# Two PSUM banks for the projection of the second attention, four for the turned, rounded and routed units

### What is the reference?

```python
x = x + _L0_xattn_ref(_layernorm(x), ctx_512, ...)   # latent attention, 16 heads
x = x + _L0_ffn_ref(_layernorm(x), ...)              # squared relu, 2048 wide, then a norm
x = x + _L1_xattn_ref(_layernorm(x), ctx_512, ...)   # the second attention
x = x + _L1_ffn_ref(_layernorm(x), ...)              # router, 64 experts, 4 per token

def _L1_xattn_ref(q, latent_kv, Wq, Wkv_expand, Wout):
    qp = q @ Wq.T
    k, v = jnp.split(latent_kv @ Wkv_expand.T, 2, axis=-1)
    ...
    scores = jnp.where(causal, jnp.einsum('bhqd,bhkd->bhqk', qh, kh) * inv_sqrt_d, finfo.min)
    attn = jax.nn.softmax(scores, axis=-1)
    out = jnp.einsum('bhqk,bhkd->bhqd', attn, vh)
    ...
    return out @ Wout.T

def _L1_ffn_ref(x, w_router, ...):
    logits = xf @ w_router.T
    top_vals, top_idx = jax.lax.top_k(logits, K)     # K = 4
    ...                                              # sort by expert, 64 slots each
    y = jnp.einsum('eci,eih->ech', silu(x_ec @ w_gate) * (x_ec @ w_up), w_down)
    ...                                              # scatter-add, plus a shared expert
```

### What was edited?

While the second attention runs, from the end of the last sums of the feed-forward network to the last projection, the projection writes only banks 0 and 1 of `acc`, by turns, and waits for the residual addition of the tile two before. Banks 2 and 3 of `acc` join the two of `tb`, so that the turned, rounded and routed units go through four banks. Outside this stretch the units use the two banks of `tb` as before. The first unit on each joined bank waits for all sums of the feed-forward network; each later one waits for the last user of its bank. The first units of the shared expert wait for the last residual addition and for the last users of the joined banks.

```diff
-        TURNS, FREED, HIGH = {}, {}, {}
+        TURNS, FREED, HIGH, BANK, LAST_USE, users = {}, {}, {}, {}, {}, {}
+        banks, wide = (tb[:, 0, :], tb[:, 1, :], acc[:, 2, :], acc[:, 3, :]), 2
         counts = {"act": 0, "dve": 0}
         for u in plan:
             if u[0] in ACT_FREES + DVE_FREES + ("rl", "rt"):
+                n = sum(BANK[v] < wide for v in TURNS) if wide == 2 else len(TURNS)
+                BANK[u] = n % wide
+                LAST_USE[u] = users.get(BANK[u])
+                users[BANK[u]] = u
                 TURNS[u] = len(TURNS)
...
+            if u == ("f_sum", LAST, ST - 1):
+                wide = 4
+            if u == ("y", LAST, ST - 1):
+                wide = 2
...
         def bank(u):
-            return tb[:, TURNS[u] % 2, :]
+            return banks[BANK[u]]
...
             def own_bank(u):
-                n = TURNS[u]
-                if n >= 2:
-                    pe.wait_ge(*FREED[ORDER[n - 2]])
+                if LAST_USE[u] is not None:
+                    pe.wait_ge(*FREED[LAST_USE[u]])
+                elif BANK[u] >= 2:
+                    pe.wait_ge(sum_done, NB * ST)
                 return bank(u)
...
             def project(b, st):
                 if st == 0:
                     pe.wait_ge(*FREED[("o", b, KT - 1)])
-                if b == 0:
+                if b == 0 and st < 2:
                     pe.wait_ge(wq_lo_done, 2 * KT)
                     pe.wait_ge(sum_done, LAST * ST + st + 1)
                 else:
-                    pe.wait_ge(res_done, NT + (b - 1) * ST + st + 1)
+                    pe.wait_ge(res_done, NT + b * ST + st - 1)
                 r = slice(st * P, (st + 1) * P)
                 for k in range(KT):
-                    mm = three_pass(pe, acc[:, st, :], ot_hi[:, k, r], ot_lo[k][:, r], wo_hi[:, k, :], wo_lo[:, k, :],
+                    mm = three_pass(pe, acc[:, st % 2, :], ot_hi[:, k, r], ot_lo[k][:, r], wo_hi[:, k, :], wo_lo[:, k, :],
                                     k == 0, k == KT - 1)
                 mm.then_inc(pv_done, 1)
...
             def shared(n):
...
-                else:
-                    pe.wait_ge(res_done, NT + LAST * ST + 2 + n)
-                    pe.wait_ge(sh_ld, 48)
+                elif n == 0:
+                    pe.wait_ge(res_done, NT + NT)
+                    pe.wait_ge(sh_ld, 48)
+                else:
+                    pe.wait_ge(*FREED[users[n + 1]])
...
-                    dve.tensor_tensor(a_xr[:, st, :], acc[:, st, :], a_xr[:, st, :], ALU.add).then_inc(res_done, 1)
+                    dve.tensor_tensor(a_xr[:, st, :], acc[:, st % 2, :], a_xr[:, st, :], ALU.add).then_inc(res_done, 1)
```

### Where does the old version spend its time?

The page is one execution under the profiler, slowest core; times in us unless marked ns, Lnnn a source line. Parts: engine busy times, 40 slices in busy tenths (PEclk is TensorE's granted clock), DMA queues, the critical chain, the costliest instruction groups (busy, mean ns, idle before and its releaser), DMA issues.

```text
span 1528.7 us, 18149 instructions
## 1 busy us (share of the span) xinstructions
PE 1417.0 (93%) x6912; PEld 1008.3 (66%) x6912; DVE 678.5 (44%) x1279; ACT 395.9 (26%) x703; POOL 406.1 (27%) x459
## 2 busy tenths in 40 slices
PE   6989999999999999999995888787999999999997
PEld 5668888888888888887773677676444444444444
DVE  3456776765435225225339777673311111111127
ACT  3323333334322212213323343331211111111110
POOL 1001111112215216216324343342222222222215
PEclk9999999998999999989998999998999999999999
DMA  8942222434221001001112231347399999999998
GB/s 253 354 138 66 84 79 79 129 111 121 73 82 55 1 28 56 1 28 42 56 49 98 101 111 56 131 148 290 132 362 397 396 392 397 398 397 398 397 396 312
DMA packets 113205, 274.90 MB, mean 180 GB/s; under 512 B 19552, under 2 KB 36960, under 8 KB 113120
## 3 DMA queue, kind: packets, MB, share of 16 engines
q1 hardware_dynamic: 92784, 232.05, 41.1%
q10 hardware_dynamic: 13456, 25.43, 4.4%
q0 software_dynamic: 6880, 16.26, 4.2%
HBM read 232.02 MB, written 41.68 MB: 179 GB/s over the span
## 4 chain that ended last, share of the span: by engine, by line
PE 75%; DVE 11%; issue 4%; ACT 2%; POOL 1%; DMA 1%; DVEq 0%; ACTq 0%; POOLq 0%
PE sc L1309 10%; PE tb L116 7%; PE tb L118 7%; PE tb L117 7%; PE acc L116 6%; PE acc L118 6%; PE acc L117 6%; PE acc L1333 5%; PE acc L1287 5%; PE sc L118 3%; PE sc L117 3%; PE sc L116 3%; PE acc L1283 2%; PE tb L1091 1%; DVE e_ht L1916 1%
## 5 line engine op out<-in xcount | busy, mean ns | idle before, releaser
L964 POOL TENSOR_TENSOR f_h_lo<-f_h,f_h_hi 128x512 fp32r<-128x512 f32 x64 | 82.7, 1292 | 310.1 <-ACT f_h_hi L1555 310.1
L1913 DVE TENSOR_TENSOR e_h<-e_sg,sc 128x384 f32<-128x384 f32 x32 | 17.7, 554 | 236.3 <-PE sc L1309 236.3
L1827 DVE TENSOR_TENSOR f_h<-f_relu 128x512 f32<-128x512 f32 x64 | 53.8, 841 | 140.9 <-ACT f_relu L1551 135.7
L116 PE MATMUL tb<-f_xt_hi,up_hi 128*128 128x512 f32 x256 | 104.9, 410 | 2.2 <-DVE a_kbd L1856 2.2
L118 PE MATMUL tb<-f_xt_lo,up_hi 128*128 128x512 f32 x256 | 103.4, 404 | 0.0
L117 PE MATMUL tb<-f_xt_hi,up_lo 128*128 128x512 f32 x256 | 103.2, 403 | 0.0
L116 PE MATMUL acc<-dn_hi,f_h_hi 128*128 128x512 f32 x256 | 100.0, 391 | 0.5 <-POOL f_h_lo L964 0.5
L111 POOL TENSOR_TENSOR e_carriers<-ident 1x1 f32<-1x1 f32 x62 | 23.3, 376 | 288.7 <-ACT e_y L1636 284.7
L118 PE MATMUL acc<-dn_lo,f_h_hi 128*128 128x512 f32 x256 | 99.7, 389 | 0.0
L117 PE MATMUL acc<-dn_hi,f_h_lo 128*128 128x512 f32 x256 | 99.6, 389 | 0.0
L1333 PE MATMUL acc<-e_wd,e_ht 128*64 128x512 f32 x384 | 89.4, 600 | 8.1 <-DVE e_ht L1916 8.1
(11 more groups left out here) (277 smaller groups left out, 3362.0 us busy)
## 6 DMA issues: line engine op xcount, KB each, us to landing
e_wd<-in_L_ffn_w_down SPq DMA_DIRECT2D x64, 768.0 KB, 18.9
e_wg<-in_L_ffn_w_gate SPq DMA_DIRECT2D x64, 768.0 KB, 17.9
e_wu<-in_L_ffn_w_up SPq DMA_DIRECT2D x64, 768.0 KB, 20.3
v_d<-f_v ACTq DMA_DIRECT2D x16, 512.0 KB, 4.7
z_v_raw<-v_d SPq DMA_DIRECT2D x64, 128.0 KB, 2.7
o_part<-sums_d SPq DMA_DIRECT2D x16, 512.0 KB, 9.8
sums_d<-zero_row ACTq DMA_DIRECT2D x1, 4352.0 KB, 16.4
f_wq<-in_L_xattn_Wq SPq DMA_DIRECT2D x16, 256.0 KB, 4.7
```

Source lines behind the costliest of these rows:

```text
L116: pe.matmul(out, l_hi, r_hi, start=first, stop=False)
L964: pool.tensor_tensor(h_lo[:, c % 2, :], h_f[:, :], h_hi[:, c % 2, :].bitcast(F32), ALU.subtract)\
L1827: dve.tensor_tensor(h_f[:, :], relu[:, :], relu[:, :], ALU.mult).then_inc(h_done, 1)
```

### How long did it take before?

| what | value |
|---|---|
| median of 3 runs | 1533.3 us (1531.48 to 1534.61) |
| the profiled execution | 1530.52 us |
| its span | 1528.7 us |
| mean granted clock of TensorE | 0.966 of full speed |
| busy: PE, DVE, ACT, POOL | 1417.0, 678.5, 395.9, 406.1 us |
| chain that ended last: PE, DVE, issue | 75%, 11%, 4% of the span |
| HBM | 179 GB/s over the span |

### What happened to the run time?

Faster: a run takes 1.6% less time than it did.

The changed kernel takes 1507.5 us (median of 4, 1506.5 to 1509.2) where the kernel before took 1532.6 us (median of 4, 1531.5 to 1534.6). The ratio is 0.9838 with a 95% interval of 0.9824 to 0.9852: 25 us less. The profiled execution after has a span of 1504.7 us with a mean granted clock of 0.974, before 1528.7 us and 0.966. The forecast was 1525 us, between 1516 and 1533.5.

The account below looks back on a forecast made before the run. The prediction took TensorE, with gaps, to set the pace where the change acts; 11.8 us of bank waits x 2/3 gave 7.9 us, nothing for the clock, so 1533.3 - 8 = 1525.3 us, predicted as 1525, between 1516 and 1533.5 us.

Parts of the forecast that it names:

- the turn and not the projection: Second attention: a unit waits for its bank's user up to four turns ago, not two; no work added or removed.
- an earlier start of the experts carries through: Expert stage: TensorE busy 166.37 of 170 us, weight loads fill slots it frees, so an earlier start should reach the end.
- The stretch that was summed: Attention before the experts: bank waits of the transposed probabilities, 4.5 + 3.0 + 2.5 + 1.8 = 11.8 us, all on the path.
- The waits that were counted: Four waits of transposed probabilities behind VectorE's operations on older units, 11.8 us; 5.7 us before cumulative counts excluded, waiting for the mask.
- The share that turns into gain: Transpositions starting sooner meet VectorE, 70% busy and in order; about two thirds of 11.8 us kept, 7.9 us.
- its gap term: Bank waits of the transposed probabilities in the attention, two thirds kept: 11.8 x 2/3 = 7.9 us.
- The clock, counted as nothing: TensorE where the change acts: a higher granted clock after shorter gaps could add a few us; nothing counted.
- The rival, late residual additions: Projection on two banks waits for residual additions, some 0.5 us a tile: about 1538 us; slower by over 0.2%: chance 0.10.

### Why was the prediction right in its direction and wrong in its size?

The forecast was 8 us faster, measured were 25 us. The main cause of the measured outcome: the units that TensorE writes for others to copy out waited for the unit two turns before, and with four banks in the turn they no longer do. In the profiled executions this closes 12.5 us of gaps between the feed-forward network and the first expert. With fewer gaps the clock is granted higher there (0.94 in place of 0.92), so the same 1252 products take 230.4 us in place of 242.7, another 12.3 us.

**That it is the turn and not the projection: right.** The forecast put the gain on bank waits of the units in the turn. With the projection on two banks alone the kernel took 1531.1 us against 1533.0, a difference that the interval does not tell from none; only the four banks bring the 25 us.

**That an earlier start of the experts carries through: right.** In the profiled executions the stretch up to the first expert is 24.8 us shorter and the whole span 24.0 us; by the medians the kernel gained 25 us.

**The stretch that was summed: wrong.** The forecast summed bank waits from 857 us on. But the plan widens the turn at the last sums of the feed-forward network, at about 800 us. By the ninth of its 32 steps (863.9 us before, 854.7 after) the changed kernel was already 9 us ahead. In those first 60 us the value blocks waited 4.9 us for a bank, the probabilities 3.1 + 2.6 us, the turned tokens 2.1 us, and the clock stood at 0.86 and 0.88. With the four banks only from the ninth step on the kernel took 1516.4 us, 8.9 us more than the changed kernel: about the part left out, its share of the clock included. Part of these 8.9 us is a lower clock in later steps, for which no run shows the reason.

**The waits that were counted: wrong.** Behind 857 us only the waits of the transposed probabilities were summed, 11.8 us. The turned tokens, the value blocks and the queries stand in the same turn; behind 857 us the tokens waited 3.0 us more and the queries 1.8. In the whole attention the probabilities waited 17.4 us and the turned tokens and value blocks another 11.9 us, nearly all for a bank; most of what was left out lies in the first 60 us. All waits of TensorE came to 50.0 us from 793 to 1039 us before and to 37.4 us up to the same unit after.

**The share that turns into gain: too high.** The forecast kept two thirds of what it counted. Of the 17.4 + 11.9 = 29.3 us of waits just named some 12.5 us net were saved as gaps, 43%. The rest came back as other waits: for data, the cumulative counts waited 11.3 us in place of 5.7 and the projection 5.8 us where no such wait stood out before 1039 us; and the turned tokens waited 3.5 us for the sums of the feed-forward network that still lay in their bank. This error and the two before it go opposite ways. Where the forecast looked, behind the ninth step, gaps shrank by 37.2 - 30.4 = 6.8 us, close to the 7.9 it had summed. So its gap term came out there, with waits left out and a share set too high; the other 5.6 us of closed gaps lie ahead of it. Gaps alone would have given 12.5 us, against a forecast of 8.

**The clock, counted as nothing: wrong, and the largest term missing.** The forecast named a gain of a few us from a higher clock and left it out of the sum. It was about half of the result, 12.3 us, and 9.2 of these lie behind the ninth step. That the clock costs time by itself was shown without removing a bank wait: with 212 products added in the waits, into a bank that nobody reads, the granted clock rose from 0.92 to 0.98 and the kernel took 1522.8 us against 1533.0. The rows stood in the profile before: in the stretches with wide gaps TensorE's clock was granted at 0.80 to 0.92, in the others at 1.00. Products of 512 columns started 0.43 us apart behind gaps of 1.41 and 0.92 us, and 0.23 us apart where the clock was full.

**The rival, late residual additions: did not come.** The forecast priced the projection's wait for the tile two before it at up to 0.5 us a tile. In the changed kernel no wait of TensorE for a residual addition appears, and with the projection on two banks alone the kernel took 1531.1 us against 1533.0. The sum was off as well: fourteen tiles at 0.5 us are 7 us, which gives 1540 us and not 1538.

**What stays open.** How the 25 us split depends on how it is asked: the busy time says 12.3 us for the clock, the filled waits 8 to 10 us, without removing a gap. No kernel was tried that closes the gaps and keeps the low clock, so the exact share of each is not settled. The clock's part also varies with equal waits: with the projection on two banks alone, the same products up to the first expert were busy 248.2 us in the profiled execution, against 242.7 us before the change. The 12.3 us are thus a difference of two single executions, uncertain by some 5 us. Nor does a run say which of the grown data waits could be removed by another order of the plan.

### What carries over to other kernels?

Where several kinds of work pass through one ring of PSUM banks in program order, sum all waits of the ring's users over the whole life of the change, from the point in the plan where it begins; then expect a part of them as closed gaps (12.5 of 29.3 us here, 43%), since the next data dependency is close behind. Add the price of the clock: take the busy time of the same products in a stretch at the high clock and in one at the low clock, since here 12.5 us of closed gaps came with another 12.3 us in the products, in two single executions. A bank that a consumer holds only briefly (here the projection's, whose residual addition keeps up with two) is better placed in the ring than kept for it.

### What was not expected of the hardware?

Adding 212 products whose results nobody reads made the kernel 8 to 10 us faster, since TensorE was granted 0.98 of its full clock in place of 0.92 up to the first expert. The two levels show in the starts of the 512-column products: 0.43 us apart at the low one (1.2 GHz) and 0.23 us at the high one (2.4 GHz); in the kernel before, at 857 us, the slow ones come behind gaps of 1.41 and 0.92 us. A single gap does not always do it: at 834.72 us the products behind a gap of 2.76 us start 0.23 us apart. The page "TensorE: Matmul & The Clock Gate" of the Trainium skill, in the section on the HAM clock gate, names the same two levels, and the trace agrees.
